# Stage 0 of a two-layer attention kernel: transitions between batches replaced by one stream of tiles in rounds

## What was changed

The transitions and their barriers are gone. A round is 16 tiles, that is 128 queries with both groups of 8 heads, and all 32 rounds of the 8 batches form one stream. Inside the tiles of round r the kernel makes the features and the queries of round r + 1, the distances and logarithms of round r + 3, and the output projection of round r - 1. A logarithm is made once, stored to memory and loaded back four times over, where before four partitions each computed it. The sines of a round are made in one go on ScalarE behind tile 11 (BURST). Layer norm and the separable features of the next batch are spread over rounds, values are made in the first four tiles of a batch, and keys between two batches. The phase's whole turns are taken off by a conversion to int16 instead of an addition of a large constant. The row maximum is written negated. Four rounds without tiles (r from -4) come first. The normalisation stays on VectorE. Transposes have one PSUM bank instead of two, as have the weighted values (two halves of it); the two banks set free serve the projections.

```diff
-            def transition(done, b):
-                some = done is not None
-                start_weave(pe_features(b), pe_queries(b), pe_keys(b),
-                            pe_project_out(done) if some else nothing(), pe_values(b))
...
-                nc.all_engine_barrier()
...
-            Sb, Gb, Tb, Ob = bank[0:2], bank[2:4], bank[4:6], bank[6:8]
+            Sb, Gb, Tb, Ob, Xb = bank[0:2], bank[2:4], bank[4], bank[5], bank[6:8]
...
+                for m in range(NJ):
+                    if 0 <= f < ROUNDS:
+                        if m % 4 == 0:
+                            sp.wait_ge(l_st[m // 4], 16 * (f + 1))
+                        if r >= 0:
+                            sp.wait_ge(g_mm, 16 * r + NJ + m + 1)
+                        if f:
+                            sp.wait_ge(f_frac, NJ * (f - 1) + m + 1)
+                        rows = logs_dram[2 * f + m // 4, m % 4 * 32:m % 4 * 32 + 32, :]
+                        sp.dma_start(feat32[:, f % 2, m, :],
+                                     rows.unsqueeze(1).to_broadcast([32, 4, S])).then_inc(l_ld[m], 16)
+                    if m == 2 and 0 <= g < ROUNDS:
+                        for k in range(2):
+                            sp.wait_ge(f_ln, 2 * g + k + 1)
+                            sp.dma_start(logs_dram[2 * g + k], logs[:, k, :]).then_inc(l_st[k], 16)
...
+            def pe_queries(f):
+                q = f % 4
+                if q == 0:
+                    pe.wait_ge(ln_out, 2 * (f // 4) + 2)
+                for g in range(HG):
+                    pe_claim(g, q_f, 2 * f + g + 1)
+                    for a in range(4):
+                        i = 4 * g + a
+                        last = project(Xb[g][:, a * P:(a + 1) * P], [(wq[:, c, i * P:(i + 1) * P],
+                                                                      xn(f // 4, c)[:, q * P:(q + 1) * P])
+                                                                     for c in range(C)])
+                    last.then_inc(q_mm, 1)
+
...
+                if s == BURST:
+                    if 0 <= r + 1 < ROUNDS:
+                        pe_queries(r + 1)
+                    if r >= 1:
+                        pe_out(r - 1)
+            def pe_round(r):
+                for s in range(16):
+                    n = 16 * r + s
+                    t = n % 64
+                    if r >= 0:
+                        pe_scores(n)
+                        pe_relation(n)
+                        if t >= 2:
+                            pe_transposes(n - 2)
+                        if t < 4:
+                            pe_value_block(r // 4, 2 * t)
+                            pe_value_block(r // 4, 2 * t + 1)
+                        if t >= 6:
+                            pe_weighted(n - 6)
+                    pe_side(r, s)
+
+            def pe_between(b):
+                n = 64 * b
+                for i in range(PAIRS):
+                    if b < B:
+                        pe_key_pair(b, i)
+                    if b and i < 2:
+                        pe_transposes(n - 2 + i)
+                    if b and i < 6:
+                        pe_weighted(n - 6 + i)
...
+            def act_burst(r):
+
+                f, g, b = r + 1, r + 3, r // 4 + 1
...
+                if 0 <= g < ROUNDS:
+                    for k in range(2):
+                        act.wait_ge(f_clip, 2 * g + k + 1)
+                        act.activation(logs[:, k, :], logs[:, k, :], ACT.Ln).then_inc(f_ln, 1)
...
+                if 0 <= f < ROUNDS:
+                    def high(m):
+                        act.wait_ge(f_sin, NJ * f + m + 1)
+                        act.activation(feat[:, f % 2, m, 0, :], wave[:, m % 3, :], ACT.Copy).then_inc(f_hi, 1)
+
+                    for m in range(NJ):
+                        act.wait_ge(f_frac, NJ * f + m + 1)
+                        if NJ * f + m >= 3:
+                            act.wait_ge(f_lo, NJ * f + m - 2)
+                        act.activation(wave[:, m % 3, :], feat32[:, f % 2, m, :], ACT.Sin, bias=col("pix_turn"),
+                                       scale=TURN).then_inc(f_sin, 1)
+                        if m:
+                            high(m - 1)
+                    high(NJ - 1)
...
+            def act_side(r, s):
+                g, b = r + 3, r // 4 + 1
+                if 0 <= g < ROUNDS and s in (0, 3):
+                    act_distance(2 * g + s // 3)
+                if r % 4 == 1 and b < B and s == 4:
+                    for c in range(C):
+                        act.wait_ge(ln_cen, 2 * b + c + 1)
+                        act.activation(lnsq[:, c, :], xn(b, c), ACT.Square).then_inc(ln_sq, 1)
+                if s == BURST:
+                    act_burst(r)
+                if 0 <= r + 1 < ROUNDS:
+                    if s in (12, 13):
+                        act_query_high(r + 1, s - 12)
+                    if s >= 12:
+                        act_separable(r + 1, s - 12)
+
+            def act_round(r):
+                for s in range(16):
+                    n = 16 * r + s
+                    t = n % 64
+                    if r >= 0:
+                        act_exp(n)
+                        if t >= 2:
+                            act_turned(n - 2)
+                        if t < 4:
+                            for i in (2 * t, 2 * t + 1):
+                                act.wait_ge(v_mm, 8 * (r // 4) + i + 1)
+                                act.activation(vv[:, i // 2, i % 2 * 512:i % 2 * 512 + 512], Xb[i % 2][:, :],
+                                               ACT.Copy).then_inc(v_out, 1)
+                    act_side(r, s)
...
+            def dve_max(n):
+                s = n % 2
+                dve.wait_ge(s_mm, n + 1)
+                if n >= 2:
+                    dve.wait_ge(s_exp, n - 1)
+                dve.tensor_reduce(small[:, s, 2:3], Sb[s][:, :], AXIS_X, ALU.max, negate=True).then_inc(s_neg, 1)
...
+            def dve_wrap(f, m):
+                x = feat32[:, f % 2, m, :]
+                dve.wait_ge(l_ld[m], 16 * (f + 1))
+                dve.tensor_scalar(turns[:, m % 2, :], x, col("pix_freq"), col("pix_phase"), ALU.mult,
+                                  ALU.add).then_inc(f_n, 1)
+                dve.wait_ge(f_n, NJ * f + m + 1)
+                dve.scalar_tensor_tensor(x, x, col("pix_freq"), turns[:, m % 2, :], ALU.mult,
+                                         ALU.subtract).then_inc(f_frac, 1)
...
+            def dve_side(r, s):
+                f, g, b = r + 2, r + 3, r // 4 + 1
+                if 0 <= g < ROUNDS and s in (1, 4):
+                    dve_clip(2 * g + s // 4)
+                if s % 2 == 0 and s <= 10 and 0 <= r + 1 < ROUNDS:
+                    dve_wrap(r + 1, 2 + s // 2)
+                if s in (12, 14) and 0 <= f < ROUNDS:
...
+                    if r % 4 == 2 and s == 0:
+                        dve_sep[0] = dve_separable(b)
+                    if r % 4 == 2 or r % 4 == 3 and s < 2:
+                        next(dve_sep[0])
+                if s == BURST:
+                    if 0 <= r + 1 < ROUNDS:
+                        dve_query(r + 1, 0)
+                        dve_query(r + 1, 1)
+                    if r >= 1:
+                        dve_residual(r - 1)
+                if s in (12, 13) and 0 <= r + 1 < ROUNDS:
+                    dve_query_low(r + 1, s - 12)
+
+            def dve_round(r):
+                for s in range(16):
+                    n = 16 * r + s
+                    t = n % 64
+                    if r >= 0:
+                        dve_max(n)
+                        if t >= 1:
+                            dve_weigh(n - 1)
+                        if t >= 6 and (n - 6) % 4 == 3:
+                            dve_output(n - 6)
...
+            def pool_round(r):
+                f = r + 1
+                if 0 <= r < ROUNDS:
+                    pool.wait_ge(r_in[r % 2], 16 * (r // 2 + 1))
+                    for c in range(C):
+                        pool.tensor_scalar(xres[:, r % 2, c, :], xres[:, r % 2, c, :], bo_g[:, c:c + 1], None,
+                                           ALU.add).then_inc(r_bias, 1)
+                if 0 <= f < ROUNDS:
+                    for m in range(NJ):
+                        pool.wait_ge(f_hi, NJ * f + m + 1)
+                        pool.tensor_tensor(feat[:, f % 2, m, 1, :], wave[:, m % 3, :], feat[:, f % 2, m, 0, :],
+                                           ALU.subtract).then_inc(f_lo, 1)
...
+            for r in range(-4, ROUNDS):
+                if r >= 0 and r % 4 == 0:
+                    pe_between(r // 4)
+                    act_between(r // 4)
+                    dve_between(r // 4)
+                sp_round(r)
+                pe_round(r)
+                act_round(r)
+                dve_round(r)
+                pool_round(r)
+            pe_between(B)
+            act_between(B)
+            dve_between(B)
+            pe_out(ROUNDS - 1)
-            for b in range(B):
```

(136 more changed lines are left out.)

610 lines of the change are left out of this document (234 added, 376 removed).

## What the kernel has to compute

```python
def _L0_xattn_ref(queries, keys, values, boxes, Wq, bq, Wk, bk, Wv, bv, Wo, bo, Wg, bg):
    ...
    emb = box_relational_embedding(boxes)   # sin and cos of 100 * log(...) * dim_mat
    g = jax.nn.relu(jnp.einsum('bnmd,hd->bhnm', emb, Wg) + bg[None, :, None, None])
    q = (queries @ Wq.T + bq).reshape(b, nq, H, D_K).transpose(0, 2, 1, 3)
    k = (keys @ Wk.T + bk).reshape(b, nk, H, D_K).transpose(0, 2, 1, 3)
    v = (values @ Wv.T + bv).reshape(b, nk, H, D_V).transpose(0, 2, 1, 3)
    a = jnp.einsum('bhqd,bhkd->bhqk', q, k) / jnp.sqrt(jnp.float32(D_K))
    mn = jax.nn.softmax(jnp.log(jnp.clip(g, 1e-06, None)) + a, axis=-1)
    out = jnp.einsum('bhqk,bhkd->bqhd', mn, v).reshape(b, nq, H * D_V)
    return out @ Wo.T + bo
...
x = x + jnp.tanh(g_xattn[0]) * _L0_xattn_ref(_layernorm(x, axis=-1), ctx_1024, ctx_1024, fside_BxSx4_0, ...)
```

## Baseline

| what | before |
|---|---|
| median of 3 runs | 4260.44 us |
| the profiled execution's own time | 4259.68 us |
| its span | 4257.9 us |
| TensorE matmul (PE) busy | 3325.6 us, 78% |
| VectorE (DVE) busy | 2970.0 us, 70% |
| ScalarE (ACT) busy | 1738.6 us, 41% |
| GpSimd (POOL) busy | 471.0 us, 11% |
| mean DMA rate | 15 GB/s |

### Profiler output for the unedited kernel

The page is one execution under the profiler, slowest core; times in us unless marked ns, Lnnn a source line. Parts: engine busy times, 40 slices in busy tenths (PEclk is TensorE's granted clock), DMA queues, the critical chain, the costliest instruction groups (busy, mean ns, idle before and its releaser), DMA issues. The chain is left out here.

```text
span 4257.9 us, 59121 instructions
## 1 busy us (share of the span) xinstructions
PE 3325.6 (78%) x23268; PEld 1681.1 (39%) x23268; DVE 2970.0 (70%) x5662; ACT 1738.6 (41%) x3030; POOL 471.0 (11%) x262
## 2 busy tenths in 40 slices
PE   2697697697697697697697697766669888898886
PEld 1253353353353353353353354433343433333332
DVE  6988888888888988988888880355534436445365
ACT  4555555555555556556556550222201202112021
POOL 2302302202202202203203200000000000000000
PEclk8898898898898898898898899877769989899898
DMA  1000000000000000000000005200000000000000
GB/s 53 16 2 6 16 2 6 16 2 6 16 2 6 16 2 6 16 2 6 16 2 6 6 2 175 87 0 0 0 21 0 0 25 5 25 0 5 25 5 10
DMA packets 43916, 65.20 MB, mean 15 GB/s; under 512 B 3788, under 2 KB 25944, under 8 KB 43640
## 3 DMA queue, kind: packets, MB, share of 16 engines
q1 hardware_dynamic: 43640, 61.43, 4.2%
HBM read 53.03 MB, written 8.39 MB: 14 GB/s over the span
## 5 line engine op out<-in xcount | busy, mean ns | idle before, releaser
L604 PE MATMUL bank<-kT,qbd 128*32 128x512 f16 x6144 | 433.7, 389 | 262.2 <-PEq L588 262.2
L657 ACT ACTIVATE eb<-bank,small 128x512 f32<-128x512 f32 x512 | 351.9, 687 | 658.8 <-DVE small L694 658.8
L692 DVE TENSOR_REDUCE small<-bank 128x1 f32<-128x512 f32 x512 | 353.9, 691 | 171.6 <-PE bank L604 169.2
L612 PE MATMUL bank<-feat,kron 128*128 128x512 f16 x1536 | 421.4, 384 | 0.0
L456 POOL TENSOR_TENSOR feat<-feat,ptT 128x1024 f32<-128x1024 f32 x64 | 216.9, 3389 | 1692.3 <-DVE ptT L416 1692.3
L677 DVE SCALAR_TENSOR_TENSOR pb<-bank,eb 128x512 f32<-128x512 f32 x512 | 354.1, 692 | 1.2 <-PE bank L612 1.2
L634 PE MATMUL bank<-ptT,vv 128*64 128x64 f32 x8192 | 345.6, 228 | 0.6
L634 PEld LDWEIGHTS bank<-ptT,vv 128*64 128x64 f32 x8192 | 278.2, 137 | 82.2 <-issue 80.5
L622 PE MATMUL bank<-ident,pb 128*128 128x128 f32 x2048 | 308.1, 273 | 3.2 <-DVE pb L682 2.7
L663 ACT ACTIVATE ptT<-bank 128x512 f32<-128x512 f32 x512 | 301.6, 589 | 13.2 <-PE bank L622 13.2
L622 PEld LDWEIGHTS bank<-ident,pb 128*128 128x128 f32 x2048 | 254.4, 141 | 101.3 <-DVE pb L682 9.5
(11 more groups left out here) (233 smaller groups left out, 5348.1 us busy)
## 6 DMA issues: line engine op xcount, KB each, us to landing
w1e<-in_w1T SPq DMA_DIRECT2D x8, 1024.0 KB, 5.7
w2e<-in_w SPq DMA_DIRECT2D x8, 1024.0 KB, 7.7
xin<-in_xT SPq DMA_DIRECT2D x8, 512.0 KB
cin<-in_ctxT SPq DMA_DIRECT2D x8, 512.0 KB, 5.3
xres<-in_xT SPq DMA_DIRECT2D x8, 512.0 KB, 3.8
x_scratch<-xres SPq DMA_DIRECT2D x8, 512.0 KB, 2.8
y1T<-x_scratch SPq DMA_DIRECT2D x2, 2048.0 KB, 15.3
xb<-x_scratch SPq DMA_DIRECT2D x8, 512.0 KB, 5.8
```

The costliest lines, as they stand in the source:

```text
L604: last = mm(Sb[s][32 * a:32 * a + 32, :], qbd[:, g, w, a, j, :], kT[:, x, 4 * g + a, :], start=(w == x), stop=(w == 1))
L612: last = mm(Gb[s][:, :], kron[:, w, HT * g:HT * (g + 1), :].rearrange("p h i -> p (h i)"), feat[:, q * NJ + j, x, :], start=False, stop=(w ...
L657: act.activation(eb[:, s, :], Sb[s][:, :], ACT.Exp, bias=small[:, s, 3:4]).then_inc(s_exp, 1)
L692: own(dve.tensor_reduce(small[:, s, 2:3], Sb[s][:, :], AXIS_X, ALU.max))
```

## Forecast, written ahead of the run

TensorE and VectorE were both put near 245 us a batch, neither running free of the other. Loading 33, preparation 65, 8 x 303 and 10 at the end gave stage 0 2532 us; with 1677 us of later stages, 4210 us (4050 to 4370).

## On the chip

New time over old: 0.9535, so faster.

| what | before | after |
|---|---|---|
| median | 4260.76 us | 4063.06 us (4060.71 to 4063.52) |
| ratio | 1 | 0.9535, 95% interval 0.9518 to 0.9551 |
| the profiled execution's own time, and its span | 4259.68, 4257.9 us | 4063.52, 4061.7 us |
| first tile starts | 173.3 us | 107.1 us |
| one batch (from first tile to first tile) | 315.7 us | 290.1 us |

The kernel is 198 us faster, where 50 us were forecast: the sign was right, the forecast size was a quarter of the measured one. The start gave 66 us, seven batch periods gave 7 x 25.6 = 179 us, and the last batch took 49 us more than its tiles and its output projection took before.

The account below looks back on a forecast made before the run.

Parts of the forecast that it names:

- first tile starts: Start of stage 0: 33 us of loading as before and an estimated 65 us of preparation.
- one batch: Stage 0: four rounds 260 us, layer norm and separable features 18, values and keys 25; 303 us against 315.6.
- overlap: Stage 0: the transition's work, 133.2 us a batch, is spread over the tiles; whole work does not shrink much.
- plain round, tiles up to the burst: In each round, 11 tiles before the burst: VectorE sets the pace at 3.1 us a tile, 34 us.
- burst and the four tiles behind it: In each round: about 15 us without exponentials, hiding queries, output projection and about one tile; with four tiles some 31 us.
- layer norm and separable features, a batch: Woven into the stream of tiles, they add about 18 us to a batch's four rounds of 260 us.
- values and keys, a batch: TensorE needs 15 us for each; where they delay tiles they add about 25 us a batch.
- last batch to the end: End of stage 0: the last batch charged 303 us like the other seven, then 10 us at the end.
- VectorE's tile: In each tile VectorE needs 0.69 + 0.69 + 0.49 us and small pieces, about 2.2 us; pace up to the burst 3.1 us.
- VectorE set the pace everywhere up to the burst: In every round's 11 tiles before the burst VectorE is the limit, at 3.1 us a tile, 34 us.
- The work itself: Per batch: TensorE about 180 + 65 us, VectorE some 240 us; both stand near 245 us.
- the 20 us that would have made the kernel slower: Burst 20 us instead of 15 by table loads and GpSimd's pace: 32 rounds lose 5 us each, about 4370 us; slower: 0.32.

## Looking back

### Why the forecast had the sign and not the size

**The main cause of the gain is overlap.** The old kernel ran TensorE full in the tiles (179.9 of 182.4 us) and half empty in a transition of 133 us. With the new kernel's own operations, but each round's side work behind its tiles instead of between them, the time was 4258.0 us, within noise the old one; woven, it is 4063.1 us. So the weaving is worth 195 us: 24.6 us in each of seven batches and 21 us in the last. TensorE's idle time in a batch fell from 67 us to 35 us. The forecast named this mechanism. That fewer operations are needed (VectorE 218 us a batch instead of 272 us) did not pay without the weaving: a batch with the side work behind the tiles took 314.7 us, an old one 315.7 us. Nor are the barriers the cause, since that kernel has none in this stage either.

**The size failed because two terms of the sum were too large, the batch and the last batch, and what was forecast is a small difference of two large sums.** Stage 0 was put at 2532 us and came to 2386 us; 6% too much of the sum is three quarters of the gain. Of the 146 us, seven batches at 303 us instead of 290.1 us are 90 us and the last batch is 64 us; the start, 9 us later than forecast, goes the other way. By steps (the plain round is the fourth of a batch, with its last interval, which holds the next batch's keys, replaced by that of the first round; what the rounds take beyond it is put down to the work woven into them):

| step | forecast | measured |
|---|---|---|
| first tile starts | 98 us | 107 us |
| plain round, tiles up to the burst | 34 us | 32.7 us |
| burst and the four tiles behind it | 31 us | 29.5 us |
| layer norm and separable features, a batch | 18 us | 13 us |
| values and keys, a batch | 25 us | 28.7 us |
| one batch | 303 us | 290.1 us |
| last batch to the end | 313 us | 248.5 us |

**First mis-sized term: VectorE's tile.** The forecast took 2.2 us for the bare tile, by adding durations of rows of the old kernel, and 3.1 us with the side work. But what counts is start to start: 1.93 us, since an operation starts before the row of the one before it has ended. What such a difference is worth was measured with the separate negation of the row maximum put back into the new kernel: the bare tile took 2.16 us, and the whole 74.6 us more. That is 2.3 us in each of 32 rounds by the mean, most of the 2.8 us by which the plain round was forecast too long. By its row the negation takes 0.15 us; it cost 0.23 us a tile, since it started only when the row maximum had ended. In the old kernel, where TensorE is busy nearly all the time in the tiles, leaving out the same step gained 8 us. Of the batch's other terms layer norm and separable features were put 5 us too high, values and keys 3.7 us too low.

**The forecast had VectorE set the pace everywhere up to the burst; it does so in some rounds only.** In the plain round the two engines are level: its tiles 2 to 10 come every 2.76 us by the mean, TensorE, which enters this stretch a little ahead, needs 2.78 us, and VectorE with its side work 2.74 us (the pace when TensorE had a product less). After work was taken off either, the other engine held the tile. In the third round, into which most of the separable features are woven, VectorE does set the pace: it is busy 28.3 of 29.1 us in tiles 2 to 10, which took 29.1 us with a product less on TensorE too, and 24.9 us without the normalisation multiply on VectorE. So taking 0.49 us a tile off VectorE gained 71 us, over half of it in that round, and not the 230 to 260 us of a pace that VectorE sets everywhere; taking a product off TensorE gained 31 us. The work itself was put at about 245 us a batch for either engine; VectorE had 217.7 us and TensorE 255.6 us.

**Second mis-sized term: the last batch.** The sum charged all eight batches alike. The last one has no next batch whose features, layer norm and keys it must make; its second and third rounds took 58.7 and 59.0 us, where other batches' took 70.0 and 67.4 us, and it ended after 248.5 us instead of the 313 us of the sum.

**Right: the burst.** It was forecast at 15 us and took 15.3 us in the plain round, 15.7 us by the mean, paced in part by GpSimd; the 20 us that would have made the kernel slower did not come. It is on the path: five buffers for the sines, so that ScalarE waits less for GpSimd, gave 33 us, and taking the logarithms and one of three table loads out gave 70 us more. The output projection moved out of it cost 100 us, 3.1 us a round of its 3.7 us: TensorE's side work there is mostly hidden, as forecast. Not forecast was that TensorE, after waiting 5.1 us for the first exponential, runs the next 3.4 us at a granted clock of 0.52.

What stays open: why two shorter bursts gained 20 us where some 85 us were expected, and how the 152 us, by which the kernel with the sines' float16 copies on VectorE got faster when GpSimd's subtraction was cut to 16 of 512 columns, divide between VectorE's faster operations and a shorter wait of ScalarE.

### What to carry to other kernels

When phases with different limits are to be woven, sum each engine's work over the whole period from start to start, not by adding durations, and look for the stretch in which one engine must stop: here 3.5 us off ScalarE's 15 us gave 103 us, more than any one operation of the tiles was worth (71 us and 75 us). Do not charge the last period for work that the others do for the period behind them. When two engines are level, relieving one alone gives little (31 us for TensorE here), and in a round where one of them sets the pace, work taken off the other gives nothing.

### What was not expected of the hardware

- VectorE slows down beside GpSimd. Over the new kernel, the conversion to int16 took 0.54 us by the median and 1.52 us where it overlapped GpSimd's subtraction, the second half of the wrap 0.75 and 1.53 us, but the row maximum, which reads PSUM, 0.69 us in both. With the sines' float16 copies on VectorE, those that overlapped GpSimd took 1.37 us, and 0.43 us when its subtraction was cut to 16 of 512 columns. The Trainium skill, "SBUF — State Buffer", section "Who interferes with whom", says that the two engines share a pair of ports under an exclusive lock, which a VectorE operation needs in a two-port mode or with two inputs from SBUF; the trace agrees for these operations. It does not settle the normalisation multiply, in place in SBUF, which went only from 0.49 to 0.63 us by the median.
- One table load can serve logarithm and exponential: with the common set loaded, the burst had two loads of 1.28 us and not three. The Trainium skill, "ScalarE: Activation LUTs", section "Table sets: the hidden batching unit", names the set; without asking for it by name, this kernel's trace shows a load at each change from exponential to logarithm.
